# A fused attention and mixture-of-experts block: low weight parts on POOL, score rows padded to 128, down product in two banks

**Profile.** The page is one execution under the profiler, slowest core; times in us unless marked ns, Lnnn a source line. Parts: engine busy times, 40 slices in busy tenths (PEclk is TensorE's granted clock), DMA queues, the critical chain, the costliest instruction groups (busy, mean ns, idle before and its releaser), DMA issues.

```text
span 428.3 us, 10156 instructions
## 1 busy us (share of the span) xinstructions
PE 399.1 (93%) x3650; PEld 375.9 (88%) x3650; DVE 319.5 (75%) x882; ACT 182.6 (43%) x406; POOL 173.6 (41%) x318
## 2 busy tenths in 40 slices
PE   1665998899999999999999999999999999999897
PEld 0665998899999999999999999999999999999786
DVE  2656589799899966996699857895789667857542
ACT  3531634254663354432553335432444257234251
POOL 3472502430476034732356025632453145025464
PEclk9967999899999999999999999999999999999999
DMA  8489927828423671229012660119100000000000
GB/s 178 114 205 233 160 84 117 167 63 148 85 68 98 119 93 52 63 67 155 27 27 75 108 103 27 43 52 162 37 20 20 21 24 27 3 26 0 26 2 24
DMA packets 30120, 33.41 MB, mean 78 GB/s; under 512 B 2744, under 2 KB 24888, under 8 KB 29904
## 3 DMA queue, kind: packets, MB, share of 16 engines
q1 hardware_dynamic: 30072, 32.78, 36.9%
HBM read 23.01 MB, written 9.76 MB: 77 GB/s over the span
## 4 chain that ended last, share of the span: by engine, by line
PE 79%; DVE 6%; DMA 6%; POOL 3%; SPq 3%; issue 2%; ACT 0%; DVEq 0%; POOLq 0%
PE bank L762 39%; PE bank L882 17%; DMA KS<-parts_d 3%; PE bank L867 3%; PE bank L835 3%; DMA x_sb<-x 3%; DVE nmax L654 3%; SPq L393 2%; PE bank L918 2%; PE bank L799 2%; PE bank L870 2%; PE bank L869 1%; PE bank L868 1%; PE bank L838 1%; PE bank L836 1%
## 5 line engine op out<-in xcount | busy, mean ns | idle before, releaser
L882 PE MATMUL bank<-VB,PT 128*128 128x68 f32 x768 | 94.0, 274 | 0.0
L882 PEld LDWEIGHTS bank<-VB,PT 128*128 128x128 f32 x768 | 90.2, 192 | 0.1
L468 ACT ACTIVATE PT<-bank 128x384 f32<-128x384 f32 x128 | 55.5, 489 | 78.2 <-PE bank L870 45.9
L586 POOL TENSOR_TENSOR hid<-gsil,ups 128x256 f32<-128x256 f32 x64 | 48.1, 755 | 98.9 <-DVE ups L746 95.1
L762 PE MATMUL bank<-x_h,wgu_h 128*128 128x256 f32 x256 | 76.0, 297 | 0.0
L762 PE MATMUL bank<-x_l,wgu_h 128*128 128x256 f32 x256 | 71.9, 281 | 0.0
L762 PE MATMUL bank<-x_h,wgu_l 128*128 128x256 f32 x256 | 71.8, 280 | 0.0
L654 DVE TENSOR_REDUCE nmax<-bank 128x12 f32<-128x384 f32 x128 | 63.0, 550 | 7.3 <-PE bank L838 7.3
L744 DVE SCALAR_TENSOR_TENSOR gsil<-th,bank 128x256 f32<-128x256 f32 x64 | 26.7, 418 | 40.6 <-ACT th L491 38.9
L592 POOL TENSOR_TENSOR hid_l<-hid,hid_h 128x256 fp32r<-128x256 f32 x64 | 46.7, 736 | 24.0 <-ACT hid_h L495 24.0
L665 DVE TENSOR_TENSOR oblk<-bank,linv 128x192 f32<-128x192 f32 x128 | 54.2, 502 | 2.2
(11 more groups left out here) (121 smaller groups left out, 958.3 us busy)
## 6 DMA issues: line engine op xcount, KB each, us to landing
parts_d<-parts SPq DMA_DIRECT2D x14, 384.0 KB, 3.1
KS<-parts_d SPq DMA_DIRECT2D x42, 128.0 KB, 7.3
QS<-parts_d SPq DMA_DIRECT2D x7, 384.0 KB, 5.5
x_sb<-x SPq DMA_DIRECT2D x8, 256.0 KB, 2.8
xres<-x SPq DMA_DIRECT2D x8, 256.0 KB, 2.8
raw<-wgu SPq DMA_DIRECT2D x8, 256.0 KB, 4.5
out<-x SPq DMA_DIRECT2D x16, 128.0 KB, 1.8
QS<-parts_d SPq DMA_DIRECT2D x7, 256.0 KB, 7.6
```

Source lines behind the costliest of these rows:

```text
L468: nc.scalar.activation(PT[k % 2][:, h % 2, :], bank_of("B", b, h)[:, 0:SC], ACT.Exp, scale=SCALE)\
L586: nc.gpsimd.tensor_tensor(hid[k % 2][:, :], gsil[k % 2][:, :], ups[k % 2][:, :], ALU.mult)\
L882: last = pe.matmul(o[:, dst:dst + PW], PT[k % 2][:, n, src:src + P], v[:, t, 2 * k + n, :], start=True, stop=True)
```

**Timings so far.**

| what | us |
|---|---|
| median of 3 runs (lowest, highest) | 432.23 (428.66, 438.18) |
| the profiled execution's own time | 430.11 |
| its span | 428.3 |
| PE busy in the span | 399.1 (93%) |
| DVE busy | 319.5 (75%) |
| ACT busy | 182.6 (43%) |
| POOL busy | 173.6 (41%) |
| busy between 20 and 40 us: PE, DVE | 11.39, 12.11 |
| busy between 60 and 80 us: PE, DVE | 16.72, 18.01 |
| busy between 80 and 100 us: PE, DVE | 19.84, 18.58 |
| busy between 200 and 300 us: PE, DVE | 100.00, 76.41 |
| low part of one gate and up chunk, 128x512, on DVE (median) | 0.683 |
| low part of the hidden rows of one expert, 128x256, on POOL (mean) | 0.736 |

**Computes.**

```python
# x: (8, 256, 256) float32
x = x + attn(layernorm(x)) @ Wo.T   # 16 heads of 16; softmax over each block of 32 keys,
                                    # blocks after the query's own left out, divided by the block count
x = x + moe(layernorm(x))

# moe: 8 experts, the 2 best of a token, their scores normalised to sum 1
inter = x @ expert_gate_up[e]       # 256 -> 2 * 128
h = inter[..., 1::2] * silu(inter[..., 0::2])
out += score[e] * (h @ expert_down[e])   # 128 -> 256
```

**Change tried.** The low parts of chunks 3 to 14 are made by POOL in place of DVE, and those who wait for them wait for a second semaphore. `sel` and the score rows `st_sb` get 128 partitions, cleared by POOL at the start, of which 24 are filled; the `sb` products then go over 128 rows. The down products of the two token halves go to a bank each, each begun by its own first product, and the clearing product is left out. The five lists and the deal of the banks are new throughout; of them only parts are shown.

```diff
 POOL_ORDER = """
-    z0.0 ln0 ln1 z0.1 qP0.0 kP0.0 qP0.1 kP0.1 ln2 qP1 kP1 ms0.0 ms0.1 qP2 ln3 kP2 ms1 ln4 qP3 kP3 ms2 res0 top0
+    z0.0 ln0 ln1 z0.1 qP0.0 kP0.0 qP0.1 kP0.1 ln2 w0.3-4 qP1 kP1 ln3 ms0.0 ms0.1 qP2 ln4 kP2 w0.5-8 ms1 w0.9-10
+    qP3 res0 w0.11-12 ms2 kP3 w0.13 ln5 w0.14 top0 hp0.0-1 hl0.0 hp0.2 hl0.1-2 hp0.3 qP4 hl0.3 res1 ln6 hp0.4
...
+SPLIT_ON_DVE = 3
...
         if stage == "dn" and k:
-            bank[stage, b, k] = bank[stage, b, 0]
             continue
-        for n in (2 * k, 2 * k + 1) if stage in ("A", "B") else (k,):
+        for n in (0, 1) if stage == "dn" else (2 * k, 2 * k + 1) if stage in ("A", "B") else (k,):
...
-        sel = sb("sel", [MAX_ROWS, NE, P], BF16)
+        sel = sb("sel", [P, NE, P], BF16)
-        st_sb = sb("st_sb", [MAX_ROWS, S], BF16)
+        st_sb = sb("st_sb", [P, S], BF16)
...
+        def wait_split(eng, count):
+
+            if count <= SPLIT_ON_DVE:
+                eng.wait_ge(lo_split, count)
+            else:
+                eng.wait_ge(lo_split_pool, count - SPLIT_ON_DVE)
...
             def load_chunk(n):
                 if n >= 2:
-                    sp.wait_ge(lo_split, n - 1)
+                    wait_split(sp, n - 1)
...
-            sp.dma_start(sel[:, :, :].rearrange("p e n -> p (e n)"), selc.bitcast(BF16)).then_inc(sel_loaded, 16)
+            sp.wait_ge(rows_cleared, 1)
+            sp.dma_start(sel[0:MAX_ROWS, :, :].rearrange("p e n -> p (e n)"), selc.bitcast(BF16)).then_inc(sel_loaded, 16)
...
-                    nc.scalar.copy(st_sb[:, :], bank[0:MAX_ROWS, 0:S]).then_inc(drained["sT"], 1)
+                    if b == 0:
+                        act.wait_ge(rows_cleared, 2)
+                    nc.scalar.copy(st_sb[0:MAX_ROWS, :], bank[0:MAX_ROWS, 0:S]).then_inc(drained["sT"], 1)
...
         def _(pool):
+            nc.gpsimd.memset(sel[:, :, :], 0.0).then_inc(rows_cleared, 1)
+            nc.gpsimd.memset(st_sb[:, :], 0.0).then_inc(rows_cleared, 1)
...
+                if stage == "w":
+                    pool.wait_ge(hi_split, k + 1)
+                    pool.wait_ge(raw_loaded[k % 2], 16 * (k // 2 + 1))
+                    nc.gpsimd.tensor_tensor(chunks[k][3], raw[k % 2][:, 0:chunks[k][1]], chunks[k][2].bitcast(F32),
+                                            ALU.subtract).then_inc(lo_split_pool, 1)
...
                 if stage == "dx":
-                    bank = bank_of("dn", b)
+                    bank = bank_of("dn", b, k)
-                    nc.vector.tensor_tensor(x1[b % 2][:, k, :], bank[:, H * k:H * (k + 1)], x1[b % 2][:, k, :], ALU.add)\
+                    nc.vector.tensor_tensor(x1[b % 2][:, k, :], bank[:, 0:H], x1[b % 2][:, k, :], ALU.add)\
...
                 if stage == "dn":
-                    if b == 0 and k == 0:
-                        pe.wait_ge(sel_loaded, 16)
                     if b == 0:
-                        pe.wait_ge(lo_split, N_GU + k // 2 + 1)
+                        wait_split(pe, N_GU + k // 2 + 1)
                     if k == 0:
-
-                        pe.matmul(bank[:, :], sel[0:1, 1, :], sel[0:1, 2:6, :].rearrange("r e n -> r (e n)"),
-                                  start=True, stop=False)
+                        for t in range(TT):
+                            wait_until_free("dn", b, t)
                     pe.wait_ge(hid_lo, at(b, NE, k + 1))
                     for t in range(TT):
-                        last = three_products(bank[:, H * t:H * (t + 1)],
+                        last = three_products(bank_of("dn", b, t)[:, 0:H],
                                               lambda a, e: (hid_h, hid_l)[a][:, e, P * t:P * (t + 1)],
-                                              lambda a, e: (wdn_h, wdn_l)[a][:, e, :], (k,), False,
-                                              k == NE - 1 and t == TT - 1)
+                                              lambda a, e: (wdn_h, wdn_l)[a][:, e, :], (k,), k == 0, k == NE - 1)
```

More of the change, by code:

```diff
@@ L65 @@
 SP_ORDER = """
[L66 to L69, removed]
+    xres0 xload1 w0.0-2 xload2 qP0.0 kP0.0 qP0.1 kP0.1 xload3 stack0.0 stack0.1 qP1 kP1 w0.3-4 xload4 stack1 qP2
@@ L70 @@
+    kP2 w0.5-8 stack2 mS1 w0.9-10 xload5 qP3 xres1 w0.11-12 kP3 mS2 stack3 xload6 qP4 xres2 kP4 stack4 mS3
+    xload7 dx0.0-1 xres3 qP5 kP5 stack5 mS4 dx1.0-1 xres4 qP6 kP6 stack6 mS5 dx2.0-1 xres5 qP7 kP7 stack7 mS6
+    dx3.0-1 xres6 mS7 dx4.0-1 xres7 dx5.0-1 dx6.0-1 dx7.0-1
 """
 ACT_ORDER = """
-    w0.0-1 xS0 w0.2 kS0.0 w0.3 qS0.0 kS0.1 qS0.1 vS0 xS1 w0.4-5 qS1 kS1 w0.6 vS1 xS2 qS2 mc0.0-1 ex0.0-1 kS2
-    w0.7 ex0.2 w0.8 mc0.2 ex0.3 mc0.3 ex0.4-7 mS1 xS3 vS2 qS3 kS3 oS0 w0.9 ex1.0-3 mS2 x2S0 ex1.4-6 top0 ex1.7
@@ L74 @@
[L74 to L83, removed]
@@ L84 @@
-    th6.0-1 hs6.0-1 bS6.1 th6.2-3 oS7 hs6.2 bS6.2 th6.4 hs6.3 th6.5 hs6.4 bS6.3 th6.6-7 x2S7 hs6.5-7 top7 sS7
-    bS7.0 th7.0-1 bS7.1 hs7.0 th7.2 hs7.1 th7.3 hs7.2 bS7.2 th7.4 hs7.3 th7.5 bS7.3 hs7.4 th7.6 hs7.5-6 th7.7
-    hs7.7
+    w0.0-1 xS0 w0.2 qS0.0 w0.3 kS0.0 qS0.1 kS0.1 vS0 xS1 w0.4 qS1 kS1 vS1 xS2 qS2 mc0.0-1 ex0.0 kS2 ex0.1 mc0.2
+    ex0.2 mc0.3 ex0.3 w0.5 ex0.4 w0.6 ex0.5 w0.7-8 ex0.6-7 w0.9 mS1 w0.10 xS3 vS2 oS0 qS3 kS3 w0.11-12 ex1.0-2
+    w0.13 mS2 ex1.3 x2S0 w0.14 ex1.4-6 top0 ex1.7 sS0 xS4 bS0.0 vS3 bS0.1 th0.0-2 oS1 hs0.0-1 ex2.0 th0.3 hs0.2
@@ new lines @@
+    qS4 hs0.3 bS0.2 th0.4-5 ex2.1 hs0.4-5 kS4 ex2.2 bS0.3 th0.6-7 hs0.6 x2S1 ex2.3 hs0.7 ex2.4-6 top1 ex2.7 mS3
+    sS1 bS1.0 th1.0 vS4 th1.1 xS5 hs1.0-1 oS2 bS1.1 th1.2-3 hs1.2 ex3.0 hs1.3 qS5 bS1.2 th1.4-5 ex3.1 hs1.4-5
+    kS5 ex3.2 bS1.3 th1.6-7 hs1.6 x2S2 ex3.3 hs1.7 ex3.4-6 top2 ex3.7 mS4 sS2 bS2.0 th2.0 vS5 th2.1 xS6 hs2.0-1
+    oS3 bS2.1 th2.2-3 hs2.2 ex4.0 hs2.3 qS6 bS2.2 th2.4-5 hs2.4 ex4.1 hs2.5 kS6 ex4.2 bS2.3 th2.6-7 hs2.6 x2S3
+    ex4.3 hs2.7 ex4.4-6 top3 ex4.7 mS5 sS3 bS3.0 th3.0 vS6 th3.1 xS7 hs3.0-1 oS4 bS3.1 th3.2-3 hs3.2 ex5.0 hs3.3
@@ new lines @@
+    qS7 bS3.2 th3.4-5 hs3.4 ex5.1 hs3.5 kS7 ex5.2 bS3.3 th3.6-7 hs3.6 x2S4 hs3.7 ex5.3-6 top4 ex5.7 mS6 sS4
+    bS4.0 th4.0-1 hs4.0-1 oS5 bS4.1 th4.2-3 hs4.2 ex6.0 bS4.2 hs4.3 th4.4-5 hs4.4 ex6.1-2 bS4.3 hs4.5 th4.6-7
+    hs4.6 x2S5 hs4.7 ex6.3-5 top5 mS7 ex6.6-7 sS5 bS5.0 th5.0-1 hs5.0-1 oS6 bS5.1 th5.2-3 hs5.2 vS7 ex7.0 bS5.2
+    th5.4 hs5.3 th5.5 ex7.1 hs5.4-5 ex7.2 bS5.3 th5.6-7 hs5.6 x2S6 ex7.3 hs5.7 ex7.4-5 top6 ex7.6-7 sS6 bS6.0
+    th6.0-1 hs6.0-1 oS7 bS6.1 th6.2-3 hs6.2 bS6.2 hs6.3 th6.4 bS6.3 th6.5 hs6.4 th6.6 hs6.5 x2S7 th6.7 hs6.6-7
@@ L87 @@
+    top7 sS7 bS7.0 th7.0-1 bS7.1 hs7.0 th7.2 hs7.1 bS7.2 th7.3 hs7.2 th7.4 hs7.3 th7.5 hs7.4 bS7.3 hs7.5 th7.6-7
+    hs7.6-7
 """
 POOL_ORDER = """
-    z0.0 ln0 ln1 z0.1 qP0.0 kP0.0 qP0.1 kP0.1 ln2 qP1 kP1 ms0.0 ms0.1 qP2 ln3 kP2 ms1 ln4 qP3 kP3 ms2 res0 top0
-    hp0.0-1 hl0.0-1 hp0.2-3 hl0.2-3 res1 ln5 hp0.4 hl0.4 hp0.5-6 qP4 hl0.5-6 hp0.7 kP4 hl0.7 ms3 top1 hp1.0-1
-    hl1.0-1 ln6 hp1.2-3 hl1.2-3 hp1.4 hl1.4 res2 hp1.5-6 hl1.5 qP5 hl1.6 hp1.7 kP5 hl1.7 ms4 top2 ln7 hp2.0
-    hl2.0 hp2.1 hl2.1 hp2.2-3 hl2.2-3 hp2.4 res3 hl2.4 hp2.5 hl2.5 hp2.6 hl2.6 hp2.7 qP6 hl2.7 kP6 ms5 top3
@@ new lines @@
+    qP3 res0 w0.11-12 ms2 kP3 w0.13 ln5 w0.14 top0 hp0.0-1 hl0.0 hp0.2 hl0.1-2 hp0.3 qP4 hl0.3 res1 ln6 hp0.4
+    hl0.4 hp0.5 hl0.5 kP4 hp0.6-7 hl0.6-7 ms3 top1 hp1.0-1 hl1.0-1 hp1.2-3 hl1.2 ln7 hl1.3 res2 qP5 hp1.4 hl1.4
+    hp1.5 hl1.5 kP5 hp1.6-7 hl1.6-7 ms4 top2 hp2.0-1 hl2.0-1 hp2.2-3 hl2.2 res3 hl2.3 qP6 hp2.4 hl2.4 hp2.5
+    hl2.5 kP6 hp2.6-7 hl2.6-7 ms5 top3 hp3.0-1 hl3.0-1 hp3.2-3 hl3.2 res4 hl3.3 qP7 hp3.4 hl3.4 hp3.5 hl3.5 kP7
+    hp3.6-7 hl3.6-7 ms6 top4 hp4.0-1 hl4.0-1 hp4.2-3 hl4.2 res5 hl4.3 hp4.4 hl4.4 hp4.5 hl4.5 hp4.6-7 hl4.6-7
@@ L98 @@
+    ms7 top5 hp5.0-1 hl5.0-1 hp5.2-3 hl5.2 res6 hl5.3 hp5.4-5 hl5.4-5 hp5.6-7 hl5.6-7 top6 hp6.0-1 hl6.0-1
+    hp6.2-3 hl6.2-3 res7 hp6.4 hl6.4 hp6.5-6 hl6.5-6 hp6.7 hl6.7 top7 hp7.0-1 hl7.0-1 hp7.2 hl7.2 hp7.3-4
+    hl7.3-4 hp7.5 hl7.5 hp7.6-7 hl7.6-7
 """
 DVE_ORDER = """
-    ln0 nx0 w0.0-1 xS0 ln1 w0.2 nx1 w0.3 qS0.0 kS0.0 qS0.1 kS0.1 ln2 xS1 w0.4 nx2 w0.5 qS1 kS1 w0.6 xS2 am0.0-7
-    ln3 qS2 kS2 o0.0-1 nx3 o0.2 am1.0-7 o0.3-6 xS3 o0.7 ln4 qS3 w0.7 kS3 oS0 am2.0-7 res0 o1.0 nm0 o1.1 x2S0 nx4
@@ L102 @@
[L102 to L111, removed]
+    ln0 nx0 w0.0-1 xS0 ln1 w0.2 qS0.0 nx1 kS0.0 qS0.1 kS0.1 ln2 xS1 nx2 qS1 ln3 kS1 xS2 nx3 am0.0-7 qS2 ln4 kS2
@@ new lines @@
+    o0.0-3 am1.0-7 o0.4-7 xS3 nx4 oS0 qS3 res0 am2.0-7 kS3 nm0 ln5 o1.0-1 x2S0 o1.2 tr0 o1.3 tp0 o1.4-7 xS4
+    gd0.0-1 nx5 gd0.2 oS1 am3.0 gd0.3 qS4 res1 ln6 gd0.4 am3.1-2 gd0.5 am3.3 o2.0 kS4 nm1 am3.4 gd0.6-7 o2.1
+    am3.5 x2S1 am3.6 o2.2 am3.7 tr1 o2.3 tp1 o2.4-7 gd1.0-1 xS5 nx6 dx0.0-1 oS2 gd1.2-3 ln7 res2 am4.0 qS5 nm2
+    gd1.4 am4.1-2 gd1.5 am4.3 o3.0 kS5 am4.4 gd1.6-7 o3.1 am4.5 x2S2 am4.6 o3.2 am4.7 tr2 o3.3 tp2 o3.4-7
+    gd2.0-1 xS6 nx7 dx1.0-1 oS3 gd2.2-3 res3 am5.0 qS6 nm3 gd2.4 am5.1-2 gd2.5 am5.3 o4.0 kS6 am5.4 gd2.6-7 o4.1
@@ new lines @@
+    am5.5 x2S3 am5.6 o4.2 am5.7 tr3 o4.3 tp3 o4.4-7 gd3.0-1 xS7 dx2.0-1 oS4 gd3.2-3 res4 am6.0 qS7 nm4 gd3.4
```

(43 more changed lines are left out.)

**Outcome.** The kernel now needs 3.3% less time.

The changed kernel takes 415.07 us, median of 4 runs (414.97 to 417.83), beside 430.63 of 4 runs of the kernel before (428.66 to 438.18). Some executions, as the one of 438.18 us, went in a slower state of the chip at a lower granted clock (20 of 44 in the old order of units, none of 30 in the new one, over all runs here), and every ratio leaves these out. Without that one the median before is 429.03 us; the ratio is 0.967, with a 95% interval of 0.960 to 0.974, so 11 to 17 us are gone. The profiled execution took 415.06 us, its span 413.2 us beside 428.3 before.

What follows compares the result with a forecast made beforehand. TensorE was taken to bound the kernel from 40 us on. From 432.2 us, 9.4 for score pairs and clearing product and 1 for the low parts were subtracted: about 421.8, rounded to 421.5 us, 8 in 10 between 414 and 429.

Steps and rivals of the forecast that it cites:

- TensorE bounds the kernel from 40 us on: Whole kernel after the opening: the cost of each product on TensorE from start to start sets the time.
- The 90% busy: TensorE in the page's slices: 90% busy or more from 40 us almost to the end, gaps only in the opening.
- Score pairs: Score products on TensorE: going from 24 to 128 rows saves about 0.09 + 0.10 = 0.19 us, for 32 pairs 6.1 us.
- The clearing product: One-row product ahead of the first down product: 0.32 us held plus 0.09 lead-in, 0.41 us eight times, 3.3 us gone.
- The low parts: Weight halves: 12 subtractions of about 0.68 us, 8 us, leave VectorE; on POOL 1.5 us each, 18 us.
- The 1 us counted as gained: Opening, 60 to 80 us: VectorE's relief fills part of TensorE's missing 3.3 us; weight loads may give that back.
- The other side: POOL's weights delay maxima of sequences 1 and 2 by 5 us each, second down bank costs 10 in waits: 443 us.
- the base: Time of the kernel before from which the forecast subtracts its gains, 432.2 us.

**Why the prediction was right, and where its terms were off.**

The main cause of the 14 us between the medians, 429.03 and 415.07, is that the 32 pairs of score products, which spread the expert scores over the partitions, now go over 128 rows like the products around them and not over 24. With 24 rows put back alone the changed kernel took 426.19 us, and of its 9.8 us of longer span 9.05 lie behind the first product with the router's weights of sequence 0, 1.13 us for each sequence. The second cause is that the one-row product which cleared the down bank is gone: put back alone it made 419.02 us, 0.45 us for each sequence. These two are 12.6 us and account for the whole steady part.

The third part of the change, the low weight parts made by POOL, is not shown to gain anything over the kernel before. Put back on VectorE, in the new order of the five lists, they made 419.69 us. But there they come early, and the old order, which had eight of the twelve on VectorE after 76 us, pays no such price. Up to sequence 0's first router product the kernel before took 95.92 us, and 92.79 in a run that changed nothing in it but padded the rows; the new order took 93.54 to 95.59 us with POOL's low parts in four profiles, and 97.78 and 98.65 with VectorE's. So POOL makes good a loss that the new order alone would bring.

- That TensorE bounds the kernel from 40 us on: right for the steady part, where a sequence became shorter by as much as its products became cheaper. The 90% busy that the prediction read from the page is not there from 64 to 86 us, where two slices have 8. In the opening TensorE waits for others, and between 45 and 98 us for VectorE where the new order has it make the low parts early.
- Score pairs, whose change from 24 to 128 rows was put at 0.19 us each and 6.1 us in all: the mechanism was right, the size too small; this is the term that was mis-sized. A pair costs 0.28 us less, 9.0 us in all. The 0.09 us saved between the last down product and the pair were read rightly. The rest was taken as the pair's 0.32 us less 0.22 us for two products, as if the next product started only once they had run. With 128 rows that product starts 0.15 us behind the start of the pair and its own successor 0.20 us later. The trace of before had shown such an early start, 0.03 us from a bfloat16 mask product to an fp32r one at 43.6 us, which was not used: the whole passage, from the last ordinary product ahead to the second one behind, would have been the thing to compare. Before, it took 0.21 + 0.32 + 0.22 = 0.75 us for four products of which an ordinary one takes 0.12, so 0.27 us too many.
- The clearing product, put at 0.41 us eight times, 3.3 us: 0.45 us for a sequence between the first router products of two sequences, 3.6 us, and 3.9 us between the medians. Right.
- The low parts, put at 1.5 us each on POOL: they took 1.27 us, twelve of them 15.2 us. The work that VectorE is relieved of, 9.2 us in the trace before, shows only as 319.5 to 315.3 us, since its normalisations took 3.1 us more and two comparisons of the ranking 1.7. The 1 us counted as gained is not shown. It stands for two larger ones that cancel: with the new order alone and all else undone the kernel took 432.33 us, 0.7% more than the kernel before, and the move to POOL gave 4.6 us in that order.
- The other side, maxima made late by POOL's weights and banks held longer by the down products, for 443 us: did not come. TensorE waited for POOL's split maxima once, 0.4 us, and from the router of sequence 2 to that of sequence 3 the profile shows no wait at all.

The predicted 421.5 us (its sum gives 421.8) lies 6.4 us over the measured 415.07. Of that 2.9 are the score pairs and 0.3 the clearing product. The rest, 3.2, is the base: it was set at 432.23 us, the median of three runs, where the kernel before has 429.03 us without its run of 438.18, and 429.33 and 428.75 in the two later comparisons. Against the 1 us counted for the low parts stand 1.4 us of the measured difference that the two products leave over, which is within its interval of 11 to 17 us.

The profile after is 2.4 us ahead of the one before at the first router product, all of it there at 42.6 us, before any expert weight is used. That is no gain of the change that these traces show. The granted clock of TensorE from 20 to 40 us was 0.83 on average there (0.50, the lower of its two levels, 1.2 of 2.4 GHz, from 32 to 36 us, behind some 4 us of idle time) and 0.74 before. Where the old order had 0.83 too, with only the rows padded, it came to that router 0.75 us ahead of the changed kernel; where the new order had 0.74, in the changed kernel with its score products over 64 rows, it came there 1.75 us later. How much of such a difference between executions is the clock stays open.

By the Trainium skill, TensorEngine Tiling (Array Packing), Tiling Modes, the modes have 32, 64 or 128 rows, and by its Key Properties a change of the mode drains TensorE. The traces agree with that: 24 and 64 rows among 128-row products cost 0.28 us a pair, while 96, 120 and 128 rows follow one another with no gap. That a drain is what the 0.28 us are, no run here shows.

**What to carry to other kernels.**

On a bound TensorE look for short products of few rows in between tall ones, and price the whole passage by starts, from the last ordinary product ahead to the second one behind; here padding 24 rows with zeros to 128 cost two fills at the start and gave 0.28 us each time, while padding to 64 would have given nothing. A helper product that only clears a bank costs as such a passage too, 0.45 us here, and can go if each accumulation has a bank of its own.

What moving work to an idle engine gains is measured against the old kernel, not against a new order without the move: in the new order POOL's low parts were worth 4.6 us, but the old order came to the first router product just as early without them, at 92.79 and 95.92 us beside 93.54 to 95.59. And the start of one profile is not compared with that of another before their granted clocks are.
